# Wide bond sums with the constant in the gelu, logit copies on ScalarE, and every second expert product on GpSimd

**Profile.** One profiled execution on the slowest core, in us unless ns is written; L12 is line 12 of the kernel. 1 busy time (PEld: TensorE's weight loads), 2 busy tenths in 40 slices (PEclk: granted clock), 3 DMA queues, 4 the chain that ended last, 5 costly groups with the idle time before them and its releaser, 6 DMA issues.

```text
span 3610.2 us, 43454 instructions
## 1 busy us (share of the span) xinstructions
PE 3003.1 (83%) x15954; PEld 1508.7 (42%) x16050; DVE 2418.0 (67%) x4577; ACT 1666.6 (46%) x2499; POOL 582.9 (16%) x425
## 2 busy tenths in 40 slices
PE   5578669997699868998699976999679986998599
PEld 1244224553246432554235532455325542355344
DVE  7447966578656876669765687648866687563465
ACT  5325514465254634456154651547434562543144
POOL 2002101311023010321003110230102300030122
PEclk7689879998999979999799987999899997999699
DMA  3330154313362153512454025530435224453333
GB/s 119 99 93 21 49 143 137 98 30 89 108 177 74 30 144 78 178 33 54 132 143 120 15 71 141 158 92 21 105 106 172 60 47 137 105 150 115 82 104 91
DMA packets 226709, 353.80 MB, mean 98 GB/s; under 512 B 32897, under 2 KB 141249, under 8 KB 224897
## 3 DMA queue, kind: packets, MB, share of 16 engines
q1 hardware_dynamic: 226497, 351.02, 34.8%
HBM read 301.70 MB, written 48.61 MB: 97 GB/s over the span
## 4 chain that ended last, share of the span: by engine, by line
PE 52%; DVE 27%; DMA 6%; ACT 5%; issue 5%; POOL 3%; SPq 1%; another core or an unknown queue 1%; DVEq 0%; ACTq 0%; POOLq 0%
DVE MX L1862 7%; DVE U L1119 6%; PE PS L2143 5%; PE PS L1969 5%; PE PS L1961 5%; PE PS L2166 5%; PE PS L2170 5%; PE PS L2077 3%; POOL D L1653 3%; DMA UU<-k_scratch 3%; PE PS L1326 3%; PE PS L2091 2%; DVE U L1112 2%; PE PS L1379 2%; ACT D L1707 1%
## 5 line engine op out<-in xcount | busy, mean ns | idle before, releaser
L1653 POOL TENSOR_TENSOR D<-D,GW 128x512 f32<-128x512 f32 x288 | 401.1, 1393 | 1183.9 <-ACT D L1742 915.4
L1000 ACT ACTIVATE U<-U 128x2048 f32<-128x2048 f32 x256 | 481.3, 1906 | 72.5 <-DVE U L1119 53.1
L1742 ACT ACTIVATE D<-PS 128x512 f32<-128x512 f32 (+1 forms) x303 | 180.6, 596 | 502.6 <-PE PS L2166 502.5
L1947 DVE SCALAR_TENSOR_TENSOR D<-D,PS 128x512 f32<-128x512 f32 (+1 forms) x303 | 206.3, 681 | 278.8 <-ACT D L1746 200.5
L1326 PE MATMUL PS<-U,resident 128*32 128x512 f32 x2048 | 309.9, 707 | 95.4 <-ACT U L1000 95.2
L2170 PE MATMUL PS<-XT,WST 128*128 128x512 f32 (+1 forms) x672 | 356.9, 613 | 38.5 <-DVE D L1947 37.7
L1119 DVE SCALAR_TENSOR_TENSOR U<-PP,RD,QB 128x512 f32<-128x512 f32 x512 | 355.1, 760 | 35.1 <-ACT QB L997 34.3
L2143 PEld LDWEIGHTS PS<-WST,D 128*128 128x128 f32 (+1 forms) x2424 | 310.4, 192 | 159.4 <-DVE D L1952 83.1
L2166 PE MATMUL PS<-XT,WST 128*128 128x512 f32 (+1 forms) x672 | 354.8, 610 | 0.0
L2143 PE MATMUL PS<-WST,D 128*128 128x128 f32 (+1 forms) x2424 | 329.4, 279 | 19.3 <-DVE D L1952 18.8
L1862 DVE TENSOR_REDUCE MX<-PS 128x2 f32<-128x1024 f32 x256 | 296.4, 1218 | 50.0 <-PE PS L2054 49.9
(11 more groups left out here) (380 smaller groups left out, 3966.7 us busy)
## 6 DMA issues: line engine op xcount, KB each, us to landing
GW<-gates_scratch SPq DMA_DIRECT2D x320, 256.0 KB, 4.4
WST<-in_pairs_dram SPq DMA_DIRECT2D x336, 192.0 KB, 2.4
U<-band_scratch SPq DMA_DIRECT2D x32, 1280.0 KB, 8.4
UU<-in_w_dram SPq DMA_DIRECT2D x64, 512.0 KB, 8.9
UU<-pad_scratch SPq DMA_DIRECT2D x8, 1792.0 KB
UU<-q_scratch SPq DMA_DIRECT2D x24, 384.0 KB
UU<-k_scratch SPq DMA_DIRECT2D x24, 384.0 KB
e_scratch<-D SPq DMA_DIRECT2D x8, 1024.0 KB, 4.9
```

The lines of the kernel that those rows point to most:

```text
L1000: e.activation(ring(i), ring(i), ACT.Gelu).then_inc(S["act"], 1)
L1653: e.tensor_tensor(av(b, l, n), av(b, l, n), GW[:, p // 2 % GWS, p % 2, :], ALU.mult).then_inc(S["gated"], 1)
```

**Timings so far.**

| | before |
|---|---|
| time of the profiled execution, us | 3612.04 |
| its span, us | 3610.2 |
| TensorE busy | 3003.1 (83%) |
| VectorE busy | 2418.0 (67%) |
| ScalarE busy | 1666.6 (46%) |
| GpSimd busy | 582.9 (16%) |
| mean granted TensorE clock | 0.908 |
| chain that ended last | PE 52%, DVE 27%, DMA 6%, ACT 5%, issue 5%, POOL 3% |
| its largest lines | DVE max of L1862 7%, DVE bond sums L1119 6%, PE L2143, L1969, L1961, L2166, L2170 5% each |

**Task.**

```python
# damage logits: gelu(EP[t-o] + QE[t]) . w_damage_out
# bond logits:   gelu(PP[t-o] + QB[t] + RD[o]) . w_bond_out   (RD: constant of the offset, per channel)
```

```python
u = x @ w_gate ; v = x @ w_up
y += gate[e] * silu(u) * v @ w_down      # all experts are computed, the unchosen have gate 0
```

**Patch.** The four narrow sums of a bond item, which also added the offset's constant, become one wide sum without it, and the gelu of such an item becomes four, each with the constant as its bias. The eight logit copies of a batch move from VectorE to ScalarE. GpSimd makes the last product of every second expert pair (20 of 42 in a batch). XT has three buffers instead of two, the last tanh of layer 3 goes to a tile of its own, NMT3 shares MG's memory, and some waits follow from this. The table of starts is new throughout, and the second batch has a table of its own. The table's numbers are left out here.

```diff
-TURN = 417.95
+TURN = 421.48
...
-    "u_ps": 42, "v2_ps": 42, "sl": 84, "gated": 40, "uv": 42, "av": 42, "down": 42,
+    "u_ps": 42, "v2_ps": 42, "sl": 84, "gated": 40, "uv": 42, "av": 22, "av_pool": 20, "down": 42,
...
-        XT_ = sb("XT", [P, 2, T])
+        XT_ = sb("XT", [P, 3, T])
...
+        TANH3 = lambda b: SB(b) if b == B - 1 else D3[:, 7 * T:8 * T].rearrange("p (j c) -> p j c", j=NT)
...
-            yield from thread(part, e, 0, range(1, B), "a_" + name)
+            yield from thread(part, e, 0, range(1, 2), "a_second_" + name)
+            yield from thread(part, e, 0, range(2, B), "a_" + name)
...
-            if l == 0 and b >= 2:
-                e.wait_ge(S["v2_ps"], at("v2_ps", b - 2, PAIRS))
+            if l == 0 and b >= 3:
+                e.wait_ge(S["v2_ps"], at("v2_ps", b - 3, PAIRS))
...
 # a_act
+            def logit_out(g, kind):
+                e.wait_ge(S["act_used"], at("act_used", b, GROUP_END[g, kind] + 1))
+                if kind == 0:
+                    e.activation(DS[:, g, :], PS(L0_BANK[g, kind]), ACT.Copy).then_inc(S["logit_out"], 1)
+                else:
+                    e.activation(BS[:, g, :], PS(L0_BANK[g, kind]), ACT.Identity, bias=SC1[:, 1:2]).then_inc(S["logit_out"], 1)
...
-                e.activation(ring(i), ring(i), ACT.Gelu).then_inc(S["act"], 1)
+                g, u, h, c, kind = item(i)
+                if kind == 0:
+                    e.activation(ring(i), ring(i), ACT.Gelu).then_inc(S["act"], 1)
+                else:
+                    for x in range(4):
+                        o = 16 * u + 4 * (3 - x) + c
+                        if x == 2:
+                            yield
+                        last = e.activation(ring(i)[:, T * x:T * x + T], ring(i)[:, T * x:T * x + T], ACT.Gelu, bias=RD[:, HOR - 1 - o:HOR - o])
+                    last.then_inc(S["act"], 1)
+                while outs < 8 and i >= GROUP_END[OUT_ORDER[outs]] + 2 and i >= 8:
+                    yield
+                    logit_out(*OUT_ORDER[outs])
+                    outs += 1
...
 # a_dve (its logit_out and the calls of it are gone)
-                    for x in range(4):
-                        o = 16 * u + 4 * (3 - x) + c
-
-                        last = e.scalar_tensor_tensor(out=ring(i)[:, T * x:T * x + T], in0=PP[:, h, PAD - o:PAD - o + T],
-                                                      scalar=RD[:, HOR - 1 - o:HOR - o], in1=QB[:, h, :], op0=ALU.add, op1=ALU.add)
+                    src = PP[:, h, :]
+                    win = bass.AP(src.tensor, src.offset + PAD - 16 * u - 12 - c, [list(src.ap[0]), [4, 4], [1, T]])
+                    last = e.tensor_tensor(ring(i).rearrange("p (q t) -> p q t", q=4), win, QB[:, h, :].unsqueeze(1).broadcast_to([P, 4, T]), ALU.add)
...
+        by_pool = [p % 2 == 1 for l in (2, 3) for p in range(npair(l) + 1)]
...
+        def product_ready(e, b, n):
+
+            if by_pool[n]:
+                e.wait_ge(S["av_pool"], at("av_pool", b, by_pool[0:n + 1].count(True)))
+            else:
+                e.wait_ge(S["av"], at("av", b, by_pool[0:n + 1].count(False)))
...
 # b_pool_pairs
                 e.tensor_tensor(av(b, l, n), av(b, l, n), GW[:, p // 2 % GWS, p % 2, :], ALU.mult).then_inc(S["gated"], 1)
+                if by_pool[n]:
+                    yield
+                    e.wait_ge(S["gated"], at("gated", b, p + 1 + (0 if l == 2 else E2 // 2)))
+                    e.wait_ge(S["uv"], at("uv", b, n + 1))
+                    e.tensor_tensor(av(b, l, n), av(b, l, n), sl(b, l, n), ALU.mult).then_inc(S["av_pool"], 1)
...
 # the pairs on VectorE
                 yield
+                if by_pool[n]:
+                    continue
                 e.wait_ge(S["uv"], at("uv", b, n + 1))
...
 # down, on TensorE
-                e.wait_ge(S["av"], at("av", b, n + 1))
+                product_ready(e, b, n)
```

More of the change, by code:

```diff
@@ L172, in laid_out @@
     return dict(x=w("L0_attn_x"), consts=packed(CONSTS + MASKS), resident=packed(RESIDENT), passing=packed(PASSING), last=packed(LAST), pairs=wst.reshape(PAIRS, P, 3 * P), w1=w1)
-TURN = 417.95
+TURN = 421.48
 STARTS = {
     "a_act": (
[8 rows of a table removed]
[9 rows of a table added]
     ),
     "a_dve": (
[9 rows of a table removed]
[9 rows of a table added]
     ),
     "a_first_act": (
[8 rows of a table removed]
[9 rows of a table added]
     ),
     "a_first_dve": (
[9 rows of a table removed]
[9 rows of a table added]
     ),
     "a_first_pe": (
[11 rows of a table removed]
[11 rows of a table added]
     ),
     "a_first_pool": (
-        -75.263, 191.371, 321.808,
+        -464.029, -288.134, 93.928,
     ),
     "a_first_sp": (
-        -410.921, -326.272, -326.272, -326.272, -326.272, -319.113, -295.546, -278.865, -278.865, -278.865, -187.664, -148.637, -47.901, -3.548, 213.208, 243.658,
-        279.329, 372.765,
+        -1025.785, -870.741, -832.267, -713.032, -705.156, -686.612, -483.682, -482.995, -418.428, -407.664, -395.171, -381.370, -182.087, -159.424, -150.016, -149.407,
+        -124.596, 1.024,
@@ L237 @@
     ),
     "a_pe": (
[11 rows of a table removed]
[11 rows of a table added]
     ),
     "a_pool": (
-        32.211, 64.008, 246.335,
+        40.508, 78.956, 278.741,
+    ),
+    "a_second_act": (
[9 rows of a table added]
+    ),
+    "a_second_dve": (
[9 rows of a table added]
+    ),
+    "a_second_pe": (
[11 rows of a table added]
+    ),
+    "a_second_pool": (
+        -382.198, -251.499, 228.236,
+    ),
+    "a_second_sp": (
+        -225.210, 89.274, 112.249, 128.477, 135.038, 153.549, 155.067, 155.067, 155.067, 155.067, 158.114, 161.058, 167.980, 169.949, 177.341, 217.159,
+        248.398, 363.016,
     ),
     "a_sp": (
-        -112.975, 160.828, 164.712, 180.512, 180.512, 180.967, 182.523, 183.077, 183.077, 183.077, 188.492, 222.079, 231.052, 233.486, 233.486, 233.486,
@@ L256 @@
-        266.443, 352.847,
+        -81.504, 91.228, 114.425, 120.369, 121.310, 121.310, 122.634, 122.634, 122.634, 122.634, 131.031, 131.031, 135.517, 135.948, 135.948, 152.837,
+        163.658, 194.308,
     ),
     "b_act": (
[13 rows of a table removed]
[13 rows of a table added]
     ),
     "b_dve": (
[14 rows of a table removed]
[14 rows of a table added]
     ),
     "b_first_act": (
[13 rows of a table removed]
[13 rows of a table added]
     ),
     "b_first_dve": (
[14 rows of a table removed]
[14 rows of a table added]
     ),
     "b_first_pe": (
[23 rows of a table removed]
[23 rows of a table added]
     ),
     "b_first_pool": (
[3 rows of a table removed]
[4 rows of a table added]
     ),
     "b_first_sp": (
[6 rows of a table removed]
[6 rows of a table added]
     ),
     "b_last_act": (
[9 rows of a table removed]
[9 rows of a table added]
     ),
     "b_last_dve": (
[9 rows of a table removed]
[9 rows of a table added]
     ),
     "b_last_pe": (
[16 rows of a table removed]
[16 rows of a table added]
     ),
     "b_last_pool": (
-        -307.574, -286.464, -286.464, -283.022, -276.642, -276.287, -275.240, -262.887, -150.591, -150.591,
+        -321.054, -321.054, -321.054, -321.054, -320.824, -215.799, -101.215, -101.215, -75.075, -75.075, -47.718, -44.415, -42.324, -42.324,
@@ L400 @@
     ),
     "b_last_sp": (
-        -475.956, -430.772, -284.496, -284.496, -279.495, -267.503, -267.503, -267.031, -250.624, -181.507, -157.836, -157.585, -157.585, -157.585, -157.585, -157.585,
-        -157.585, -120.726, -98.893, -98.893, -98.893, -98.893, -56.060, -56.060, -56.060, -56.060, -37.497, -36.878, 131.181, 321.314, 332.509, 383.307,
+        -841.574, -841.574, -841.574, -841.574, -810.885, -807.103, -798.115, -578.787, -413.558, -366.834, -328.147, -328.147, -252.449, -252.218, -251.886, -203.721,
@@ L404 @@
+        -200.895, -200.895, -93.648, -84.893, -80.762, -60.140, -38.621, -35.219, -35.219, -35.073, -35.073, -15.719, 107.898, 254.451, 291.957, 343.372,
     ),
     "b_pe": (
[23 rows of a table removed]
[23 rows of a table added]
     ),
     "b_pool": (
[3 rows of a table removed]
[4 rows of a table added]
     ),
     "b_sp": (
[6 rows of a table removed]
[6 rows of a table added]
     ),
     "c_act": (
[5 rows of a table removed]
[5 rows of a table added]
     ),
     "c_dve": (
[7 rows of a table removed]
[7 rows of a table added]
     ),
     "c_pe": (
[9 rows of a table removed]
[9 rows of a table added]
     ),
     "c_pool": (
-        99.346, 99.626, 99.626, 114.115, 116.694, 125.768, 169.198, 173.173, 205.969, 205.969, 214.667, 232.866, 234.706, 255.822, 266.084, 286.921,
-        286.921, 286.921, 286.921, 286.921, 286.921, 296.888, 314.990, 330.205, 330.205, 399.142, 433.553, 503.601, 536.697, 545.755, 545.755, 554.311,
[3 rows of a table added]
@@ L573, in build @@
         LO = lambda b: LO_[:, b % 2]
-        XT = lambda b: XT_[:, b % 2, :]
+        XT = lambda b: XT_[:, b % 3, :]
         flat = lambda t: t.rearrange("p j c -> p (j c)")
@@ L655, in build @@
         NM3 = sb("NM3", [P, NT, 3 * NH], BF16)
```

(50 more changed lines are left out.)

**Forecast.** TensorE was taken as the scarce engine (83% busy), except around the bond sums and first expert pairs, where VectorE was busier. Sum: 3616 - 53 - 20 + 10 + 20, about 3573 us; predicted 3572 us, range 3505 to 3640.

**Effect.** The edit hardly moved the run time (-0.42%).

The changed kernel takes 3602.51 us (median of six runs, 3591.36 to 3606.11) against 3617.99 us for the kernel before over the same rounds: ratio 0.9958, 95% interval 0.9942 to 0.9975. That is a gain of 15 us where 44 were forecast.

What follows compares the result with a forecast made beforehand.

Steps and rivals of the forecast that it cites:

- 9 us in every turn: Bond sums and first expert pairs: wide sums and work leaving VectorE together give about 9 us a turn, inside TensorE's 14 idle.
- the new order of the programs: Whole kernel: the new table of starts, like the third XT buffer, was counted as nothing net.
- 80 us stretch: Bond sums and first expert pairs: TensorE busy 66 us and VectorE 73, so TensorE is not the scarce engine there.
- the sums' term: Bond stage: 128 wide sums give VectorE back 88 us, about 6/10 on the chain, so 53 us gained.
- one-wide-gelu-for-four term: Bond items on ScalarE: four narrow gelus replace one of 1.91 us, each item's latency growing by about half a us.
- ScalarE's longer gelus: Bond stage: ScalarE can take the added work at 57 to 65% busy, but longer item latency takes back 10 us.
- GpSimd's products: Long pair stage: odd products about 0.6 us later, half slack; 160 pairs at 0.1 to 0.2 us, 20 us lost.
- a term of 20 us: VectorE: eight logit copies per batch and 160 of 303 last products leave it, mostly off the chain; 20 us gained.
- The other side: Long pair stage: GpSimd's second pass holds TensorE 0.6 us on 160 pairs, 96 us; about 3660 us; slower by over 2% 0.13.

**Why the prediction was wrong.**

The forecast was 3572 us with 3505 to 3640 and no change beyond 2% as the likeliest; the time was 3602.51 us, ratio 0.9958. The time lay in the range, but the gain was a third of the forecast one, and the account of it was wrong in its main terms.

**The main cause.** The prediction took time that VectorE gets back for time of the kernel, 9 us in every turn, and counted the new order of the programs as nothing. A full turn, in which one batch's first half is woven with the second half of the batch before, took 425.06 us before and 425.07 after, as the mean of five in one profiled execution each. With the wide sums alone put into the kernel before, VectorE was busy 9.3 us less in a bond stage, and the mean turn fell by 0.6 us. With the new order, its buffers and its logit copies alone a turn took 431.8 us, about 40 us more in the whole kernel, and the wide sums and the GpSimd products together brought back 55: that leaves the measured 15. The gain of the changed kernel lies outside the five full turns: 7.2 us before batch 3 and 13.4 us behind the first bond sum of batch 8, between two profiled runs that differ by 20.6 us where the medians differ by 15.

**The wide sums: relief of VectorE was taken for time.** The prediction gave them 53 us on the chain, because VectorE was the busier engine in an 80 us stretch and TensorE had 14 us idle there. Alone in the kernel before, they gave 18 us (3615.64 to 3597.27, ratio 0.9956), as much as the whole change. The first batch, whose bond stage has no other batch beside it and in which VectorE was busy 90 of 100 us, had its softmax tanh 7.3 us earlier. In the bond stage of batch 6, where TensorE has 118 us of work, the stage fell by 3.2 us, from 134.4 to 131.2. A later stretch of the same turn, up to layer 3's last row maximum, grew by 3.0, with TensorE busy 3.5 us longer at a granted clock of 0.70 instead of 0.79. Neither the busy time of VectorE nor its share of the chain told what a turn would gain. Which waits would have to shorten together for a turn to shorten stays open.

**The size of the sums' term was off as well.** The prediction multiplied mean durations, 4 x 0.76 against 2.35, and had 88 us. Instructions that follow each other on VectorE overlap: the 512 narrow sums were busy 355.1 us, the 128 wide ones 290.8, which is 64 us. The one-wide-gelu-for-four term has the same trap in the other direction: four take 326.0 / 128 = 2.55 us against 1.91, 0.64 more per item. The Trainium skill, ScalarE: Activation LUTs, "What ACT_TABLE_LOAD costs", gives for a pointer bias 280 ns + 0.833 ns per element, with 93 ns of overlap between neighbours; an estimate from that is 4 x 707 - 3 x 93 = 2.55 us. The trace agrees, with 711 ns for one and 2.55 us for four.

**ScalarE's longer gelus, taken back at 10 us, cost no full turn in the new order.** With one wide gelu and the constant left out of the changed kernel, ScalarE was 74.5 us less busy and the full turn 425.58 us, no shorter. The whole kernel had ratio 0.9949 against 0.9958, some 3 us by the ratios and not clear of the noise; the first tanh came at 112.3 us instead of 115.5.

**GpSimd's products: the cost was real, its place wrong.** The prediction let each odd product hold TensorE 0.1 to 0.2 us in the long pair stage, 20 us in all. Added to the wide sums in the old order they cost 29 us (3597.27 to 3625.89), but in the turn of batch 6 that stage did not grow, 115.9 to 113.9 us. Part of the cost lay in the hand-over to the next batch: GpSimd works in its program's order, and the next batch's layer norm had its power on GpSimd behind a product that waited for VectorE, 1.96 us late in the turn shown. From the last gate product to the next bond sum every full turn lost 1.8 us, and one lost 3.5. The greatest single piece, 10 us between the first bond sums of batches 2 and 3, was mostly TensorE working slower: it was busy 110.0 us in that long pair stage at a granted clock of 1.00 and 114.8 us at 0.97 with the products, for 602 matmuls each, and in the hand-over 23.7 us at 1.00 and 26.3 at 0.88. Whether the products brought the lower clock was not shown.

**The new order was counted as nothing net; it is the largest term.** With narrow sums and all products on VectorE, the new order with its buffers and its copies on ScalarE took 3656.83 us, ratio 1.0111, about 40 us more than before, and a full turn 431.8 us. TensorE's work in five full turns was the same (1820.5 and 1821.3 us), its idle time 338.5 us instead of 304.0. Giving this kernel the wide sums or the GpSimd products alone brought it to 1.0063 and 1.0065, 17 us each; both together brought it to 0.9958, 55 us. So the products that cost 29 us in the old order beside the wide sums (about 32 by the ratios) saved about 38 by the ratios in the new one beside them, from 1.0063 to 0.9958 of about 3616 us. The parts do not add: their worth depends on the order in which the engines' programs are laid out, and the two moves first had to pay for what the new order had cost. Why the new order is slower by itself was seen only in part: with the wide sums and the products on VectorE, TensorE waited 34.7 us for them, against 7.8 in the changed kernel and 18.8 in the kernel before. The logit copies, which shared a term of 20 us with the products, were not measured alone, nor were the third XT buffer and the table.

**The other side** was forecast as GpSimd holding TensorE in every pair, 3660 us. TensorE's matmuls waited for GpSimd's product 2.2 us in the whole changed kernel.

**What to carry to other kernels.**

In a kernel woven from two streams, find a landmark that recurs once a turn and measure its period before pricing a move: time freed on an engine is worth something only where the period, or a stretch outside the turns, is set by it. Here 9 us less VectorE work per turn was worth 0.6 us of the mean turn, while the same edit gained 7 us where the stage ran alone. Read TensorE's busy time and granted clock beside the period: single turns of one kernel differed by 5 us with them. Judge a change of order and the moves that it was laid out for together, and in both orders: the GpSimd products cost about 30 us in one and saved about 38 in the other. A second job on an in-order engine should be checked first against the small operation that the next stage needs from it.

**What the runs showed of the hardware.**

- Neighbouring fp32 passes on VectorE overlap by some 0.08 us: the narrow sum lasts 0.74 us, and eight in a row took 5.38 us. One pass of 2048 took 2.29, four of 512 about 2.7, so the fusion is worth 0.4 us (0.5 by the busy times, 64 us over 128 items) and not the 0.7 that the means suggest.
- GpSimd's 128x512 fp32 product lasts 1.27 us in the median, and at most 3.19 us for the last product in the changed kernel and 3.57 us for the gate product in the kernel before. The gate product's mean was 1393 ns before and 1318 after the change. The fall goes with the new order, where it was 1292 ns with narrow sums and no last products on GpSimd; with these products it rose, from 1372 to 1415 ns in the old order and from 1306 to 1318 in the new one, both with wide sums. What stretched the long ones was not tested.
- TensorE's granted clock moved a turn of this kernel by some us: the same work took 358 us of a turn at 0.95 and 368 us at 0.93. In one hand-over, with GpSimd's products in the old order, TensorE was busy only 2.2 of 4.6 us, as it waited 2.4 us for the layer norm; in the next 6 us it was busy throughout at a granted clock of 0.58, that is mostly at the lower of its two levels, 1.2 instead of 2.4 GHz. In the next five hand-overs of that execution it waited 0.96 us for the norm each time; behind that wait the clock was 1.00 in four and 0.93 in one.
